# Order of the first chunk's work on VectorE and TensorE, and of the first loads of the expert stage, in a two-layer adaLN kernel

**Profiler page.** One profiled execution on the slowest core, in us unless ns is written; L12 is line 12 of the kernel. 1 busy time (PEld: TensorE's weight loads), 2 busy tenths in 40 slices (PEclk: granted clock), 3 DMA queues, 4 the chain that ended last, 5 costly groups with the idle time before them and its releaser, 6 DMA issues.

```text
span 2587.2 us, 36298 instructions
## 1 busy us (share of the span) xinstructions
PE 2432.6 (94%) x13912; PEld 1474.6 (57%) x13912; DVE 920.6 (36%) x2014; ACT 1498.9 (58%) x2160; POOL 416.1 (16%) x442
## 2 busy tenths in 40 slices
PE   7997699997978879999999999999999999999999
PEld 5786588874556642222222222222236888888888
DVE  4777222226658862111210121021133333334332
ACT  2331122213446679999999999999994332332331
POOL 1245200007334421001000100010010000000000
PEclk9998799998989989999999999999999999999999
DMA  9922666643112353111411221011003000000000
GB/s 386 392 86 96 226 234 230 233 152 95 38 44 107 109 139 94 46 45 38 108 46 42 66 80 30 18 45 57 7 5 151 25 25 8 18 25 25 25 9 9
DMA packets 110848, 233.79 MB, mean 90 GB/s; under 512 B 17332, under 2 KB 55988, under 8 KB 107844
## 3 DMA queue, kind: packets, MB, share of 16 engines
q1 hardware_dynamic: 102228, 179.03, 21.5%
q10 hardware_dynamic: 2304, 35.65, 3.2%
q0 software_dynamic: 6144, 16.79, 2.0%
HBM read 133.89 MB, written 97.58 MB: 89 GB/s over the span
## 4 chain that ended last, share of the span: by engine, by line
PE 35%; ACT 25%; issue 7%; DVE 4%; POOL 2%; DVEq 0%; ACTq 0%; POOLq 0%
ACT pq_prob L1883 24%; PE pq_ps L1755 6%; PE pq_ps L1738 5%; PE pq_ps L1740 5%; PE pq_ps L1739 5%; PE pq_ps L1653 4%; PE pq_ps L1635 3%; PE pq_ps L1511 1%; POOL pq_prob L1487 1%; PE pq_ps L1557 1%; PE pq_ps L1713 1%; PE pq_ps L1764 1%; DVE pq_headsq L2011 0%; PE pq_ps L1580 0%; DVE pq_xh L1997 0%
## 5 line engine op out<-in xcount | busy, mean ns | idle before, releaser
L1883 ACT ACTIVATE pq_prob<-pq_ps 128x1024 f32<-128x1024 f32 (+3 forms) x1152 | 987.0, 1116 | 31.4 <-PE pq_ps L1635 25.5
L1653 PE MATMUL pq_ps<-pq_prob,s_vx 128*17 128x512 f32 (+3 forms) x4608 | 568.9, 566 | 11.6 <-POOL pq_prob L1487 9.5
L1635 PEld LDWEIGHTS pq_ps<-pq_qst,pq_kst 50*128 50x128 f32 x2304 | 207.8, 184 | 568.3 <-ACT pq_prob L1883 523.7
L1635 PE MATMUL pq_ps<-pq_qst,pq_kst 50*128 50x512 f32 (+3 forms) x2304 | 491.6, 466 | 17.0 <-ACT pq_prob L1883 13.2
L1487 POOL TENSOR_SCALAR_AFFINE_SELECT pq_prob<-pq_prob 128x512 f32<-128x512 f32 x128 | 86.6, 677 | 888.8 <-ACT pq_prob L1883 888.8
L2049 DVE RECIPROCAL pq_out_n<-pq_den 128x512 f32<-128x512 f32 x32 | 107.3, 3353 | 267.4 <-DMA pq_den<-den 267.3
L2043 DVE COPY pq_o_sb<-pq_ps 128x512 f32<-128x512 f32 x32 | 22.0, 687 | 506.5 <-PE pq_ps L1653 506.2
L1653 PEld LDWEIGHTS pq_ps<-pq_prob,s_vx 128*17 128x17 f32 x4608 | 76.5, 95 | 158.7 <-issue 127.2
L688 ACT ACTIVATE l_ex_hid<-l_ps,l_ex_w 128x256 f32<-128x256 f32 x78 | 32.8, 471 | 211.4 <-PE l_ps L561 211.4
L1915 ACT ACTIVATE f_ha<-pq_ps 128x512 f32<-128x512 f32 x96 | 57.4, 598 | 158.1 <-PE pq_ps L1740 157.9
L561 PE MATMUL l_ps<-l_ex_xT,l_ex_w 128*128 128x256 f32 x624 | 141.8, 380 | 0.3 <-ACT l_ex_xT L682 0.3
(11 more groups left out here) (327 smaller groups left out, 3611.6 us busy)
## 6 DMA issues: line engine op xcount, KB each, us to landing
xs<-l_zeros ACTq DMA_DIRECT2D x16, 2176.0 KB, 21.0
l_ex_w<-w2s SPq DMA_DIRECT2D x39, 640.0 KB, 5.7
l_ex_w<-in_w SPq DMA_DIRECT2D x39, 514.0 KB, 3.7
l_ex_xt<-xs SPq DMA_DIRECT2D x39, 256.0 KB, 2.7
xs<-l_ex_y SPq DMA_DIRECT2D x39, 256.0 KB, 2.2
kT<-pq_turned SPq DMA_DIRECT2D x8, 1024.0 KB, 4.2
qT<-pq_turned SPq DMA_DIRECT2D x8, 1024.0 KB, 4.2
pq_kst<-kT SPq DMA_DIRECT2D x64, 128.0 KB, 2.9
```

Of the source, the lines that this page charges most:

```text
L1635: last = nc.tensor.matmul(ps[:, 2 * pair_of[m] + a, q0:], kst[g % 2][64 * a:64 * a + 50, pair, kc * CH + j * P:kc * CH + (j + 1) * P], qst ...
L1653: last = nc.tensor.matmul(ps[32 * h:32 * h + VW, 6 + u % 2, q0:], vx[:, kc, j, (g * GH + h) * VW:(g * GH + h + 1) * VW], prob[:, n % RING, ...
L1883: nc.scalar.activation(prob[:, n % RING, 2 * pair:2 * pair + 2, q0:], ps[:, 2 * pair_of[m]:2 * pair_of[m] + 2, q0:], ACT.Exp).then_inc(exp ...
```

**Starting point.**

| what | value |
|---|---|
| median of 3 runs | 2590.32 us (2588.01 to 2593.62) |
| the profiled execution's own time | 2588.89 us |
| its span in the trace | 2587.2 us |
| TensorE matmuls busy | 2432.6 us (94%) |
| ScalarE busy | 1498.9 us (58%) |
| VectorE busy | 920.6 us (36%) |
| GpSimd busy | 416.1 us (16%) |
| first projection starts | 21.72 us |
| first table value used, first weight load of the expert stage | 265.82 us |
| TensorE idle between its last matmuls of the pipeline and block 0's transposes | 21.21 us |
| rows' load in the expert stage, issue to landing | 2.5 to 5.8 us, median 2.7 |
| one projection of a chunk, first step and a later one | 9.81 and 7.03 us |

**Reference program.**

```python
mod = silu(L0_c) @ L0_wmod                     # six vectors: sa, ca, ga, sb, cb, gb
ga, gb = sign(ga) * max(|ga|, 0.25), the same for gb
h = layernorm(x) * (1 + ca) + sa
x = x + ga * decayed_attention(h, Wv, Wk, bk, Wq, bq, Wo)   # blocks of 128 rows, sigmoid q and k
h = layernorm(x) * (1 + cb) + sb
x = x + gb * moe(h, Wg, W1, b1, W2, b2)        # top 2 of 8 experts, 256 -> 512 -> 256, relu
```

**Patch.** VectorE does the first chunk's statistics ahead of keeping the modulation columns. Its half of `hT` for chunk 0 comes ahead of the gates, of the fold into `wv0`, and of chunk 1's statistics. TensorE does the fold product behind the transposes of chunk 0 instead of ahead of them. SyncE loads two blocks' weights in place of five ahead of the experts' rows; those of blocks 2 to 4 are issued behind their rows.

```diff
@@ SyncE
-                for n in range(WR):
+                for n in range(2):
                     e = sp.value_load(s["table"][0:1, 0, n:n + 1], min_val=0, max_val=E0 - 1)
                     sp.dma_start(ex_w1[:, n], w1_d[e]).then_inc(ex_w1_loaded[n], 16)
                     sp.dma_start(ex_w2[:, n], w2_d[e]).then_inc(ex_w2_loaded[n], 16)
...
                         sp.dma_start(ex_xt[:, i], xs[at]).then_inc(ex_x_loaded[i], 16)
-                        if m >= 0:
+                        if n >= 2:
                             sp.dma_start(ex_w1[:, i], w1_d[e]).then_inc(ex_w1_loaded[i], 16)
                             sp.dma_start(ex_w2[:, i], w2_d[e]).then_inc(ex_w2_loaded[i], 16)
@@ TensorE
-                pe.wait_ge(v_loaded, 32)
-                for h in range(KH):
-                    for k in range(KH):
-                        last = nc.tensor.matmul(bank[4][:, h * D:(h + 1) * D], wvT[:, k, h * P:(h + 1) * P], wo0[:, k, :], start=k == 0, stop=k == KH - 1)
-                last.then_inc(wv_done, 1)
...
                             last.then_inc(trans_done, 1)
+                    if a == 0:
+                        pe.wait_ge(v_loaded, 32)
+                        for h in range(KH):
+                            for k in range(KH):
+                                last = nc.tensor.matmul(bank[4][:, h * D:(h + 1) * D], wvT[:, k, h * P:(h + 1) * P], wo0[:, k, :], start=k == 0, stop=k == KH - 1)
+                        last.then_inc(wv_done, 1)
@@ VectorE
                 spread_silu(0)
-                keep_columns(1, 0, bank[6][:, 0:4])
                 v.wait_ge(x_loaded[0], 16)
                 stats_of(0, 0)
+                keep_columns(1, 0, bank[6][:, 0:4])
                 normalise(0, 0)
-                keep_gates(0)
-                v.wait_ge(wv_done, 1)
-                v.wait_ge(gates_ready, 1)
-                for h in range(KH):
-                    last = nc.vector.scalar_tensor_tensor(s["wv0"][:, h, :], bank[4][:, h * D:(h + 1) * D], 1.0 - DECAY, s["gates"][:, 0, :],
-                                                          ALU.mult, ALU.mult)
-                last.then_inc(wv_ready, 1)
-                spread_silu(1)
-                v.wait_ge(x_loaded[1], 16)
-                stats_of(0, 1)
...
                         nc.vector.tensor_scalar(hT[:, 1, :], bank[1][:], s["modc"][:, 3:4], s["modc"][:, 1:2], ALU.mult, ALU.add).then_inc(hT_dve, 1)
+                    if a == 0:
+                        keep_gates(0)
+                        v.wait_ge(wv_done, 1)
+                        v.wait_ge(gates_ready, 1)
+                        for h in range(KH):
+                            last = nc.vector.scalar_tensor_tensor(s["wv0"][:, h, :], bank[4][:, h * D:(h + 1) * D], 1.0 - DECAY, s["gates"][:, 0, :],
+                                                                  ALU.mult, ALU.mult)
+                        last.then_inc(wv_ready, 1)
+                        spread_silu(1)
+                        v.wait_ge(x_loaded[1], 16)
+                        stats_of(0, 1)
```

**After the run.** Run time stayed within half a per cent, up by 0.35%.

The changed kernel took 2598.95 us (median of 20 runs, 2585.19 to 2608.09), the kernel before 2589.3 us in 20 runs (2586.3 to 2593.62). The ratio is 1.0035, 95% interval 1.0026 to 1.0044. It became slower, by 9.7 us in the medians, and its times spread over 23 us where those of before spread over 7. The profiled execution is the second longest of the 20: 2606.27 us, span 2604.6 us, 17.4 us above the span of before.

What follows compares the result with a forecast made beforehand. The prediction took TensorE's wait for VectorE and the experts' late rows as the limits, with everything behind bound by work that moves forward. Gains of 5 + 5 = 10 us, less 1 for losses, gave 2581 us, between 2575 and 2587.

Steps and rivals of the forecast that it cites:

- VectorE's order held up the first projection: First chunk: TensorE's projection waits for VectorE's half; starts 3.6 us earlier, runs up to 2.8 us shorter; counted 5 us.
- this lead is kept if the later steps pass it on ... I expect little loss: First scatter: GpSimd waits longer than 4.24 us for zero stores, but has slack; 1 us taken off for losses.
- the expert stage's start: Last scatter to block 0: two blocks' weights ahead let scatters land and rows load sooner; counted 5 us.
- late weights of blocks 2 to 4: Expert stage: these weights are needed more than 10 us after the start, so they shouldn't be missed.
- The other side: Late weights for blocks 2 to 4, early lead lost at zero stores, some 3 us wait added: 2593 us; slower 0.04.

**Why the prediction was wrong.**

**The main cause.** The first chunk's new order starts the second step 10.3 us earlier, and with it ScalarE's second batch of zero stores (31.46 us in place of 41.77). In the kernel before, the pause of 3 us between the first two batches let 736 packets of the sync queue's loads through. It is gone. Beside the zeros these loads of x chunks and of `w2` get about 7% of the DMA engines' time and 26 packets in a microsecond. The first load of `w2`, there at 56.2 us before, is there at 107.86 us, GpSimd waits 50.3 us for it, and one step of the pipeline lasts 55.96 us in place of 25.54. Issuing the same stores 10 to 11 us later, with all else as changed, brought the time from 2598.95 to 2575.78 us. Issuing them earlier in the kernel before, with nothing else changed, slowed it from 2588.54 to 2594.75 us. That the timing of the later batches makes the loss is shown by these two runs. How the load's delay of some 50 us adds up is not: the pause accounts for 28 us by an estimate from the packets. With the first chunk's part of the change alone (2603.91 us) the first batch went out almost as before, and some 19 us of the delay were left over.

**Right in kind, too small in size: VectorE's order held up the first projection.** The prediction said that the projection starts 3.6 us earlier and may run up to 2.8 us faster. It starts 5.85 us earlier (15.87 for 21.72 us). The forecast left out that the statistics also begin earlier, at 7.46 us for 9.75, so that the transposes start at 13.15 us for 14.92, and it counted the fold product at 2.23 us, which took 1.89. It takes 7.03 for 9.81 us, at a granted clock of 1.00 for 0.66 between 20 and 30 us, and the value product, which the forecast did not count, takes 3.70 for 5.25 us. The front was counted at 5 us and gave 10.3 us.

**Wrong: "this lead is kept if the later steps pass it on ... I expect little loss".** This step failed. The prediction looked at the zero stores only where GpSimd waits for them, at the first scatter, and there it was right: with the zero stores of steps 1 to 3 put behind the step's sigmoids, that wait was 15.1 us in place of 4.24 and cost 1.9 us. It did not ask what the earlier stores do to the loads that share the DMA engines with them. The profile of before had the sign: the DMA share was 1.0 from 20 to 110 us, and ScalarE issues a batch at the head of each of the first four steps. A step that starts earlier moves 8.7 MB (4 x 2176 KB) of stores ahead of loads that were to come through first.

**Right: the expert stage's start.** The prediction counted 5 us for two blocks' weights ahead of the rows in place of five. With that alone the kernel took 2583.69 us against 2588.54, 4.9 us less. The terms held too: the rows' load was issued 2.0 us sooner behind the last scatter (forecast 2.5), block 0 started 3.1 us sooner behind that issue (forecast 3.1), and 0.9 us were given back by block 2 (forecast 1). The feared late weights of blocks 2 to 4 did not show: in that run's trace TensorE has no wait for weights between 281 and 340 us.

**The other side.** The way to a slower time that the prediction named, with a chance of 0.04, had late weights and a lead lost at the zero stores, at 2593 us. The zero stores were the right place, but the way was another: not a lead lost at their end, but loads starved while they run.

**The size.** With the zero stores of steps 1 to 3 put behind the sigmoids, and all else as changed, the kernel took 2575.78 us, 12.8 us below the 2588.54 of before. Its second step began at 32.22 us in place of 41.10, a lead of 8.9 us; that less 1.9, and the 4.4 to 4.9 us of the expert stage's start, make 11.4 to 11.9 of them. So the two gains were real and added up; the collision took back 23 us in the medians. In single executions it took back very different amounts: the changed kernel's times reach from 2585.19 to 2608.09 us, and what decides it in each is open.

**What to carry to other kernels.**

When a change lets a stage begin earlier, list what that stage issues at its head, bulk stores above all, and ask which transfers were getting through in the pause ahead of it. A filler of large packets that nobody needs soon should be issued behind the loads that somebody waits for, by a wait or by its place in the program, and not left to the pace of the steps. A rise in the spread of a kernel's times can be a sign of such a race between queues: here it was 23 us with the collision and 7 before, and 5 us in 4 runs with the later stores put back.

**What the runs showed of the hardware.**

- Two queues on the same DMA engines share by packets, not by bytes. At 38 to 46 us they moved 209 and 211 packets, 3.24 and 0.21 MB, and in each stretch of 4 us from 22 to 78 us of the changed kernel the two counts differed by 3 packets at most.
- A queue with 1 KB packets beside one with packets of 15.5 KB on average fell to 0.09 to 0.11 MB in 4 us, about 26 GB/s, while all together moved about 426 GB/s. Almost alone, between 42 and 45 us of the kernel before, it moved 736 packets and 1.15 MB in 3 us, about 383 GB/s.
- While a queue was starved, its issuer stood too: beside the zeros the issue of one `w2` load took 20.5 us, and that of the load at 53.83 us 14.4 us (in the kernel before, one x load took 13.9 us), where an issue in the first 10 us takes 0.2 to 0.7 us.
- The clock after work and after a pause: with TensorE busy 9.83 us of the ten between 10 and 20 us, the granted clock of the next ten was 1.00 (2.4 GHz); with 5.96 us busy and 5.77 us idle ahead of the projection it was 0.66, that is, partly at 1.2 GHz.
